# Stacked key and value projections, centred output weight, slots as counts; self-attention's first normalisation on ScalarE with a GpSimd bias

## The diff under test

- The context's 96 rows are three blocks of 32. They are laid out twice, as blocks (0, 1, 2, 1) and (0, 2, 0, 2), each filling 128 rows; the weights likewise. The "main" weight holds the three high blocks and the low part of block 1 below them, the "rest" weight the low parts only. A product is then one matmul of 128 rows, one of 96 rows (low context with high weight) and one of 64 rows, where two outputs share the rest, one on rows 0 to 63 and one on rows 64 to 127.
- The output weight's columns are centred once at the start, so that the output's mean is zero. VectorE now only multiplies it by `g_out`; ScalarE squares the output and sums it.
- `self_apply` (the first normalisation) goes from VectorE to ScalarE, with a bias that GpSimd computes.
- Slots are counted from each expert's first slot on, with fewer small VectorE operations; the load of W1 comes later; the idle matmuls before the experts are 62 and 6 where they were 58 and 0.

```diff
             def split_ctx(g):
...
                 pool.tensor_copy(ctxT_hi[:], ctxT[:]).then_inc(s["ctx_hi_set"], 1)
...
-                pool.tensor_tensor(ctxT_lo[:], ctxT[:], ctxT_hi[:].bitcast(F32), ALU.subtract).then_inc(s["ctxT_split"], 1)
+                pool.tensor_tensor(ctxT_lo[:], ctxT[0:C, 0], ctxT_hi[0:C, 0].bitcast(F32), ALU.subtract).then_inc(s["ctxT_split"], 1)
...
             def self_rstd(g):
 
                 pool.wait_ge(s["r1_var"], g + 1)
+                alone(pool)
+                pool.tensor_scalar(nm1[:], mv1[:, :, 0], -1.0, None, ALU.mult)
                 rsqrt(rs1[:], mv1[:, :, 1], lnt[:, 0, :]).then_inc(s["x1_rstd"], 1)
+                pool.wait_ge(s["x1_rstd"], g + 1)
+                alone(pool)
+                pool.tensor_tensor(nb1[:], nm1[:], rs1[:], ALU.mult).then_inc(s["x1_bias"], 1)
...
         def _(act):
...
+            def self_apply(g):
+
+                act.wait_ge(s["x1_bias"], g + 1)
+                wait(act, s["x1_saved"], g)
+                wait(act, s["r2_done"], GB * (g - 1) + 1)
+                for b in range(GB):
+                    last = nc.scalar.activation(x1[:, b, :], r1[:, b, :], ACT.Identity, scale=rs1[:, b:b + 1], bias=nb1[:, b:b + 1])
+                last.then_inc(s["x1_done"], 1)
...
+            def square_out(n):
+
+                act.wait_ge(s["out_scaled"], n)
+                wait(act, s["out_rstd"], n - 1)
+                nc.scalar.activation(squares[:], ps_w[:, W, 0:D], ACT.Square, accum_out=sq_o[:]).then_inc(s["out_var"], 1)
...
                         if not ahead:
                             exp_half(cnt, k, 0)
+                    if k == 3 and more(g):
+                        self_apply(g + 1)
+                    if q:
+                        square_out(GB * g + (k - 1))
                     if p:
                         keep_OT(cnt, 0)
...
         def _(dve):
...
-            def out_stats(g, k):
+            def centre_wout():
+
+                dve.wait_ge(s["wout_in"], 16)
+                chain.link(v.tensor_reduce(wmean[:], wout_sb[:], AX_X, ALU.add))
+                chain.link(v.tensor_scalar(wmean[:], wmean[:], -1.0 / D, None, ALU.mult))
+                v.tensor_tensor(wout_sb[:], wout_sb[:], wmean[:].unsqueeze(2).broadcast_to([128, H * E // 128, D]),
+                                ALU.add).then_inc(s["wout_set"], 1)
+
+            def out_scale(g, k):
 
                 dve.wait_ge(s["wout_done"], GB * g + (k - 1))
-                chain.link(v.bn_stats(st_o[:], ps_w[:, W, 0:D]))
-                alone(dve)
-                v.bn_aggr(mv_o[:], st_o[:]).then_inc(s["out_var"], 1)
-                dve.wait_ge(s["out_var"], GB * g + (k - 1))
-                v.scalar_tensor_tensor(centred[:], ps_w[:, W, 0:D], mv_o[:, 0:1], g_out_bc[:], ALU.subtract,
-                                       ALU.mult).then_inc(s["out_centred"], 1)
+                v.tensor_tensor(scaled[:], ps_w[:, W, 0:D], g_out_bc[:], ALU.mult).then_inc(s["out_scaled"], 1)
...
-                    if k == 3 and more(g):
-                        dve.wait_ge(s["x1_saved"], g + 1)
-                        self_apply(g + 1)
...
         def _(pe):
...
+            def keys_main(g, i, bank):
+
+                free(g, i, bank)
+                at, to = slice(2 * E * i, 2 * E * (i + 1)), bank(i)[:, 0:GB * S2]
+                mm(to, wk_main[:, at], ctxT_hi[:, 0].rearrange("p b j -> p (b j)"), start=True, stop=False)
+                mm(to, wk_main[0:C, at], ctxT_lo[:].rearrange("p b j -> p (b j)"), start=False, stop=False)
+
+            def keys_rest(i, bank):
+
+                rows = slice(64 * (i % 2), 64 * (i % 2 + 1))
+                mm(bank(i)[:, 0:GB * S2], wk_rest[rows, 2 * E * i:2 * E * (i + 1)],
+                   ctxT_hi[rows, 1].rearrange("p b j -> p (b j)"), start=False, stop=True).then_inc(s["a_done"], 1)
...
                     if i < HP:
-                        at = slice(2 * E * i, 2 * E * (i + 1))
-                        mm3(bank(i)[:, 0:GB * S2], (wk_hi[:, at], wk_lo[:, at]),
-                            (ctxT_hi[:].rearrange("p b j -> p (b j)"),
-                             ctxT_lo[:].rearrange("p b j -> p (b j)"))).then_inc(s["a_done"], 1)
+                        keys_main(g, i, bank)
+                        if i % 2 == 1:
+                            keys_rest(i - 1, bank)
+                            keys_rest(i, bank)
...
                         for j in range(2):
-                            last = mm3(ps_v[:S2, j, :], (ctxT_hi[:, k, :], ctxT_lo[:, k, :]),
-                                       (wv_hi[:, BANK * j:BANK * (j + 1)], wv_lo[:, BANK * j:BANK * (j + 1)]))
+                            mm(ps_v[:S2, j, :], ctxT_hi[:, 0, k, :], wv_main[:, BANK * j:BANK * (j + 1)], start=True, stop=False)
+                            mm(ps_v[:S2, j, :], ctxT_lo[:, k, :], wv_main[0:C, BANK * j:BANK * (j + 1)], start=False, stop=False)
+                        for j in range(2):
+                            rows = slice(64 * j, 64 * (j + 1))
+                            last = mm(ps_v[:S2, j, :], ctxT_hi[rows, 1, k, :], wv_rest[rows, BANK * j:BANK * (j + 1)],
+                                      start=False, stop=True)
```

More of the change, by code:

```diff
@@ L58 @@
 BANK = 512
+RB = 32
+BLOCK_ORDERS = (0, 1, 2, 1), (0, 2, 0, 2)
 DW = D + 3
@@ L62 @@
 TRING = 4
-assert CAP % SG == 0 and GPX % 2 == 1 and SKIP > TOKENS * K2
+assert C == 3 * RB and CAP % SG == 0 and GPX % 2 == 1 and SKIP > TOKENS * K2
 class Chain:
@@ L155, in decoder @@
         rs1, rn1 = sb("rs1", [T, GB]), sb("rn1", [T, 2, GB])
+        nm1, nb1 = sb("nm1", [T, GB]), sb("nb1", [T, GB])
         lnt = sb("lnt", [T, 3, GB])
@@ L186, in decoder @@
         picked = sb("picked", [T, GB, X], BF16)
[L187 to L191, removed]
+        dlt, ex, gate = sb("dlt", [T, GB]), sb("ex", [T, GB]), sb("gate", [T, GB])
+        pos, taken, limit = sb("pos", [T, GB, X]), sb("taken", [T, X]), sb("limit", [T, X])
+        at, over = sb("at", [T, 2, GB, X]), sb("over", [T, GB, X])
+        place = sb("place", [T, 2, GB])
         slot, slot_last = sb("slot", [T, 2, GB], I32), sb("slot_last", [T, 2, GB], I32)
-        result_row = sb("result_row", [T, 2, GB])
         s = {}
         for name in """self_in small_in causal_set wq_in wk_in wv_in wout_in ffn_in mask_in ident_set unused_set rows_set token_no zero_set consts setup_qk setup_done
-                       mask_set mask_lower null_set wq_scaled wq_his wq_split wk_his wk_split wv_split ctx_hi_set sel_set
+                       mask_set mask_lower null_set wq_scaled wq_his wq_split wk_rest_in wk_main_cast wk_main_set wk_rest_cast wk_rest_set wv_cast wv_set ctx_hi_set sel_set
                        x_in xT_in ctx_in xs_filled ys_filled x2_saved scattered
@@ L213, in eb @@
                 return early.enter_context(nc.sbuf_tensor(name, shape, dt))
+            wq_hi, wq_lo = eb("wq_hi", [D, H * E], F32R), eb("wq_lo", [D, H * E], F32R)
+            wk_main, wk_rest = eb("wk_main", [128, H * E], F32R), eb("wk_rest", [128, H * E], F32R)
             wqT_a, wkT_a = eb("wqT_a", [D, D]), eb("wkT_a", [D, D])
-            wq_f, wk_f, wv_f = eb("wq_f", [D, H * E]), eb("wk_f", [C, H * E]), eb("wv_f", [C, H * E])
+            wq_f, wk_f, wv_f = eb("wq_f", [D, H * E]), eb("wk_f", [128, 2, H * E]), eb("wv_f", [128, 2, H * E])
+        w1_all = sb("w1_all", [D, X, 2 * FI])
         xgT_hi, xgT_lo = sb("xgT_hi", [D, SG], F32R), sb("xgT_lo", [D, SG], F32R)
@@ L340, in flat_of, with ctx_of @@
                 return part.rearrange("o p n -> (o p) n")
+            def ctx_of(i):
+                part = ctxT_in[i:i + 1] if isinstance(i, int) else ctxT_in[bass.ds(i, 1)]
+                return part.rearrange("o p r n -> (o p) r n")
             def load_xT(g):
@@ L384, in _ @@
             group(NG - 2)
+            sp.wait_ge(s["a_done"], H * NG)
+            sp.dma_start(w1_all[:], w1.rearrange("e d f -> d e f")).then_inc(s["ffn_in"], 16)
             group(NG - 1)
@@ L479, in _ @@
             chain.link(pool.memset(zeros[:], 0.0))
-            chain.link(pool.memset(unused[:], 0.0))
-            pool.memset(taken[:], 0.0).then_inc(s["zero_set"], 1)
+            pool.memset(unused[:], 0.0).then_inc(s["zero_set"], 1)
             split_ctx(0)
@@ L492, in _, with rsqrt @@
                 chain.link(pool.memset(routed[:, j, :, D + 2], float(1 - j)))
+            chain.link(pool.tensor_scalar(taken[:], rev[:], -float(CAP), float(X * CAP), ALU.mult, ALU.add))
+            chain.link(pool.tensor_scalar(limit[:], rev[:], -float(CAP), float((X + 1) * CAP), ALU.mult, ALU.add))
             pool.memset(top[:], 0.0).then_inc(s["consts"], 1)
-            def rsqrt(dst, var, plus):
+            def rsqrt(dst, var, plus, of=1.0):
                 alone(pool)
-                chain.link(pool.tensor_scalar(plus, var, EPS, None, ALU.add))
+                chain.link(pool.tensor_scalar(plus, var, of, EPS, ALU.mult, ALU.add))
```

(109 more changed lines are left out.)

60 lines of the change are left out of this document (29 added, 31 removed).

## What the kernel has to compute

```python
x = layernorm(x + self_attn(x, Wq, Wk, Wv))            # one head of width 128, causal
q = (layer_norm(x) * g_norm) @ cross_Wq                # 16 heads of width 64
k, v = split(ctx @ cross_Wkv)                          # and one null key and value for each head
o = softmax(q k^T / 8, masked) @ v
x = layernorm(x + layer_norm(o @ cross_Wout) * g_out)
logits = x @ Wg.T                                      # 8 experts, top 2, capacity 2560 each
h = gelu(xe @ W1[:, :256]) * (xe @ W1[:, 256:])        # the tokens routed to each expert
x = layernorm(x + sum of gate * (h @ W2))              # tokens over the capacity are dropped
```

## The kernel as it stood

| | |
|---|---|
| time, median of 3 (range) | 1260.67 us (1258.01 to 1261.43) |
| profiled execution: time, span | 1259.79 us, 1257.8 us |
| TensorE matmul (PE) busy | 1160.7 us, 92% of the span |
| TensorE weight load (PEld) | 980.6 us, 78% |
| VectorE (DVE) | 951.2 us, 76% |
| GpSimd (POOL) | 734.5 us, 58% |
| ScalarE (ACT) | 714.5 us, 57% |
| chain that ended last | PE 69%, DVE 13%, issue 8%, POOL 5%, DMA 3%, ACT 2% |

### One profiled run, no edit

One profiled execution on the slowest core, in us unless ns is written; L12 is line 12 of the kernel. 1 busy time (PEld: TensorE's weight loads), 2 busy tenths in 40 slices (PEclk: granted clock), 3 DMA queues, 4 the chain that ended last, 5 costly groups with the idle time before them and its releaser, 6 DMA issues.

```text
span 1257.8 us, 28612 instructions
## 1 busy us (share of the span) xinstructions
PE 1160.7 (92%) x9880; PEld 980.6 (78%) x9880; DVE 951.2 (76%) x2200; ACT 714.5 (57%) x1134; POOL 734.5 (58%) x818
## 2 busy tenths in 40 slices
PE   6999999999999999999999999999998899999910
PEld 4888888888888888888888888888875588887810
DVE  3768787878778787878787877878786277776747
ACT  4666666666666666666666666666653133333316
POOL 5344475647464565647474646556566277777756
PEclk8999999999999999999999999999998899999965
DMA  7560210101010000101010101000001223332348
GB/s 250 215 182 26 74 42 13 42 15 35 17 31 25 23 29 18 38 10 44 17 35 13 35 17 31 25 23 21 5 22 37 64 88 102 91 90 79 95 139 278
DMA packets 62187, 76.62 MB, mean 61 GB/s; under 512 B 8538, under 2 KB 44387, under 8 KB 62144
## 3 DMA queue, kind: packets, MB, share of 16 engines
q1 hardware_dynamic: 52928, 59.06, 15.3%
q0 software_dynamic: 9216, 17.01, 4.1%
HBM read 35.73 MB, written 42.39 MB: 62 GB/s over the span
## 4 chain that ended last, share of the span: by engine, by line
PE 69%; DVE 13%; issue 8%; POOL 5%; DMA 3%; ACT 2%; DVEq 0%; POOLq 0%; ACTq 0%; SPq 0%
PE ps_work L1323 9%; PE ps_turned L1207 8%; PE ps_values L1309 8%; PE ps_scores L1295 6%; PE ps_values L1211 4%; PE ps_work L1211 3%; POOL result_rows L624 3%; PE ps_values L1213 3%; PE ps_values L1212 3%; PE ps_scores L1552 3%; PE ps_work L1213 3%; PE ps_work L1212 3%; PE ps_turned L1211 2%; PE ps_scores L1290 2%; PE ps_turned L1212 2%
## 5 line engine op out<-in xcount | busy, mean ns | idle before, releaser
L528 POOL TENSOR_TENSOR P<-P,rec 128x968 f32<-128x968 f32 x128 | 230.9, 1804 | 172.8 <-DVE rec L958 171.8
L946 DVE TENSOR_REDUCE top<-ps_scores 128x8 f32<-128x968 f32 x128 | 147.7, 1154 | 77.0 <-PE ps_scores L1295 73.7
L624 POOL DMA_INDIRECT result_rows<-kT,qT x160 | 157.3, 983 | 74.8 <-issue 47.6
L700 ACT ACTIVATE P<-shifted,rn 128x968 f32<-128x968 f32 x128 | 140.8, 1100 | 84.8 <-DVE shifted L949 84.5
L534 POOL DMA_INDIRECT routed_rows<-routed,slot x120 | 124.5, 1038 | 88.7 <-DVE slot L1005 55.3
L956 DVE TENSOR_REDUCE total<-P 128x8 f32<-128x968 f32 x128 | 147.9, 1156 | 28.9 <-ACT P L700 25.4
L949 DVE TENSOR_TENSOR shifted<-ps_scores,top 128x968 f32<-128x968 f32 x128 | 149.3, 1166 | 5.5
L1309 PE MATMUL ps_values<-PT,V 121*64 121x128 f32 x2048 | 143.4, 280 | 5.0 <-ACT PT L652 4.7
L1207 PE MATMUL ps_turned<-ident,P 128*121 128x128 f32 x1024 | 143.8, 283 | 1.9 <-POOL P L528 1.8
L652 ACT ACTIVATE PT<-ps_turned 121x1024 f32<-121x1024 f32 x128 | 130.3, 1018 | 19.8 <-PE ps_turned L1207 16.3
L1207 PEld LDWEIGHTS ps_turned<-ident,P 128*121 128x121 f32 x1024 | 121.6, 183 | 22.5 <-issue 18.3
(11 more groups left out here) (235 smaller groups left out, 2425.4 us busy)
## 6 DMA issues: line engine op xcount, KB each, us to landing
routed_rows<-unused SPq DMA_DIRECT2D x20, 524.0 KB, 6.6
qT<-routed_rows SPq DMA_DIRECT2D x40, 262.0 KB, 2.7
qT<-result_rows SPq DMA_DIRECT2D x16, 512.0 KB, 4.6
xT<-in_xT_dram SPq DMA_DIRECT2D x16, 256.0 KB, 2.6
x_raw<-in_x_dram SPq DMA_DIRECT2D x16, 256.0 KB, 2.7
result_rows<-zeros SPq DMA_DIRECT2D x8, 512.0 KB, 6.7
result_rows<-x SPq DMA_DIRECT2D x16, 256.0 KB, 2.3
out_dram<-P SPq DMA_DIRECT2D x16, 256.0 KB, 3.7
```

What stands on the lines that cost most here:

```text
L528: pool.tensor_tensor(part, part, rec[half][:].unsqueeze(2).broadcast_to([T, HH, KEYS]), ALU.mult).then_inc(s["probs_normed"], 1)
L624: pool.indirect_dma_start(out=ys_d, out_offset=bass.IndirectOffsetOnAxis(ap=xg[u % RING][:, r, D:D + 1].bitcast(I32), axis=0), in_=yg[u % ...
L700: nc.scalar.activation(P[k % 2][:, HH * half:HH * (half + 1), :].rearrange("p h j -> p (h j)"), shifted[half][:].rearrange("p b h j -> p ( ...
L946: chain.link(v.tensor_reduce(top[:], scores, AX_X, ALU.max))
```

## A guess before measuring

TensorE was taken to bound the sixteen groups. Stacking 29 us plus VectorE 5, less ScalarE 8 and the start 3, gave 23 us gained, so 1238 us, with a range of 1219 to 1255.

## On the chip

Slower: a run takes 3.3% more time than it did.

The changed kernel took 1300.38 us (median; 1298.77 to 1300.75) against 1259.34 us before: slower, ratio 1.0326, interval 1.0311 to 1.0341. That is 41 us more where 23 us less was forecast. The profiled execution's span is 1297.0 us. The mean granted clock of TensorE was 0.97 of full speed in both, so the clock isn't the cause.

A forecast was written before the change was run, and what follows sets the result against it.

The forecast's parts named there:

- The stacking: Key and value projections in the sixteen groups: paired 64-row matmuls cost one, six fall to five, 1.8 us a group, 29 us gained.
- VectorE's relief: Output statistics and first normalisation leave VectorE; TensorE waits less at step 1, 0.3 us a group, 5 us gained.
- ScalarE at step 3: Normalisation (some 1.2 us) and square (half a microsecond) delay the PT copy; partly won back, 0.5 us a group, 8 us lost.
- The start: Before the groups: larger context and weights to load and split, output weight to centre, about 3 us lost.
- The strongest way to the other side: 64-row matmuls don't overlap, ScalarE delays step 3 by 1 us in every group: about 1275 us; slower had chance 0.06.

## Afterwards

### Why the prediction was wrong

The main cause of the 41 us: two parts of the change each make the groups longer. With the normalisation put back on VectorE alone the kernel took 1276.2 us, 24.2 us less than the 1300.4 us of the change; with its 64-row matmuls made 128 rows high as well it took 1258.4 us, another 17.8 us less, which is the time before (1258.6 us in the same session). Undone together they take away the whole loss. What is left of the change (the centred output weight with its square, the slot counting, the later load) is worth nothing in sum: a group stays 0.25 us longer, the start is 2 us longer, and the end is 4 us shorter.

A group is 2.94 us longer in the changed kernel. Read from the step times of these kernels, 1.1 us of it is the 64-row matmuls, 0.80 us the normalisation in ScalarE's order at step 3, 0.79 us a collision of VectorE and GpSimd at step 2 that is gone when the normalisation is put back, and some 0.2 us the rest.

**The stacking (forecast: 29 us gained; measured: a loss).** The prediction said that two 64-row halves run side by side and cost one matmul, so that a set of six matmuls falls to five. The first part held: with each pair issued twice (one run, 1320.6 us), the second pair took 0.22 us, as one matmul of 128 rows does. The step that failed is the next one, that nothing else is paid: a set was to fall from six matmuls' time to five's, and it rose. The switch from 128 rows to 64 cost 0.19 us and the switch back another 0.19, and each set of six matmuls has one of each: 0.22 us gained, 0.38 lost. A set of key parts went from 1.30 to about 1.50 us. With 128-row rests and nothing else undone, steps 0 and 1 fell from 12.03 and 12.12 us back to 11.88 and 11.97, the figures of before.

A sign of the price stood in the trace of before. Its chain shows the first matmul of a 96-row projection behind the 64-row scores (505.96) and behind the weighted values with their 64 columns (538.07), each with a later one of the same projection (start us, us, what):

```profile
505.96 0.43 PE ps_values L1211
506.39 0.23 PE ps_values L1212
...
538.07 0.41 PE ps_turned L1211
...
538.70 0.21 PE ps_turned L1213
```

Each first one takes 0.2 us more. It could have been something else: no run took these places apart, and the first matmul at 530.34, behind the 128-row matmuls of the routing, takes 0.33 us, 0.1 more than those after it, without any such change. But 0.2 us is what the switch cost where it was measured. The score matmuls, from which the overlap was read, come sixteen in a row, so that row shows the halves at their best and no switch.

**VectorE's relief (forecast: 5 us gained; measured: none).** The prediction gave 0.3 us a group at step 1, as three operations on the output became one. VectorE's busy time did fall by 49 us, but step 1 got longer by 0.15 us. With the 64-row matmuls and the normalisation undone and this relief kept, it was 11.97 us, as before, and step 2 was 12.35 against 12.33. In the trace after, the mask of the self-attention scores waits 0.60 us for TensorE right behind the shorter operation, so the time became a wait:

```profile
533.80 0.69 DVE L928 TENSOR_TENSOR sS<-ps_work,causal 128x512 f32<-128x512 f32 x1 [0.60 <-PE ps_work L1263]
```

**ScalarE at step 3 (forecast: 0.5 us a group lost, 8 us; measured: 0.80 us a group, some 12 us).** The prediction put the normalisation and the square between the exponential and the copy of the transposed probabilities, which TensorE needs, and took off a part for VectorE's earlier delivery. The mechanism was right. The four activations of the normalisation took 1.63 us, not 1.2, and stood where the prediction had them; TensorE waited 0.72 us for it, and with the normalisation back on VectorE the step fell by 0.80 us. The term was mis-sized, by 0.3 us a group.

**The collision (not in the forecast; measured: 0.79 us a group).** The prediction moved the output's statistics from VectorE to ScalarE, said that at steps 0 to 2 the added work falls into ScalarE's idle time, and counted no new meeting of engines. VectorE's relief itself made one: the sums that GpSimd waits for at step 2 came 0.7 us earlier, and the output's reciprocal root, which had ended 0.61 us ahead of them, now ends 0.10 us behind them. So the residual on VectorE and the scaling of the probabilities on GpSimd are set off by the same event. GpSimd won by 40 ns, and the residual took 1.91 us where it had taken 0.31. The trace of before showed that such a meeting has a price: at step 3 the residual took 1.24 us, having started 0.70 us behind GpSimd's scaling. One added wait at step 2, which makes GpSimd come second, took 10.4 us off the changed kernel. Statistics back on VectorE ended it too (13.8 us less, 0.27 us a group of it at step 3), and so, unexpectedly, did the normalisation: about half of its 24.2 us is the collision, 0.79 of 1.59 us a group. That was luck of 0.1 us: in that kernel GpSimd starts 0.17 us after the root where it started 0.08, and VectorE 0.12 us after it as before. Why GpSimd starts later there stays open.

**The start (forecast: 3 us lost).** The prediction charged the larger loads and the centring. The first value projection began at 36.6 us, not 35.5, but with one wait added at step 2, behind this start, it began at 37.2, so 1 us isn't clear of the variation from trace to trace. The end gave 4 us back, which the prediction left out.

The parts overlap: undone one at a time, 64-row matmuls, normalisation and statistics give 12.6, 24.2 and 13.8 us, more than the 41 us, since two of them end the same collision; and the 128-row rest matmuls alone gain less than beside the normalisation (12.6 against 17.8 us), since TensorE then waits longer for ScalarE at step 3 (at most 0.9 us where it was 0.7) and for VectorE at step 2 (0.8 where it was 0.6).

The strongest way to the other side was named as halves that don't overlap, with 1 us of ScalarE at step 3, for 1275 us. The sign of its outcome came about, but not its cause: the halves overlap, and the stacking lost by the switches.

### What to carry to other kernels

Before packing a few matmuls into half the rows, look in the trace for the first matmul behind each change of tile height and price both switches: sixteen 64-row matmuls in a row took 0.89 us where sixteen of 128 rows took 1.80, but a single pair that saved 0.22 us paid 0.38 us here. When an operation is moved to another engine, or taken off one, ask which two engines are now set off at once, and look whether one operation has two lengths in the trace of before (here 0.31 and 1.24 us). An engine that is busy only 57% of the time (ScalarE before) still has steps without a gap, and these are the ones that count.

### What the runs showed of the hardware

- A change between 128-row and 64-row matmuls cost 0.19 us each way: the next weight load started only about when the matmuls ahead ended (idle 0.35 and 0.23 us on the weight-load side), while loads between matmuls of 128 and 96 rows ran under the matmul before. The Trainium skill, page "TensorEngine Tiling (Array Packing)", section "Key Properties", says: "Changing tiling mode (not just tile) drains the TensorE". The traces agree, with these idle times; the price of 0.19 us is theirs.
- A VectorE operation with two inputs in SBUF was held by a GpSimd operation of the same kind that had started first, until that one was through: in the eight traces here every residual that started behind GpSimd's scaling, by 0.04 to 1.6 us, ended 0.14 to 0.15 us after it, and took from 1.91 down to 0.37 us. In the other order, with the residual 50 ns ahead, the residual took its usual 0.35 us and the scaling 1.96 us in place of 1.80. The Trainium skill, page "SBUF — State Buffer", section "Who interferes with whom", states that such a VectorE operation contends with a GpSimd operation that reads SBUF, and that issue order decides who blocks. Both orders were seen here, with 40 to 50 ns between them.
- A wait that was added made the kernel 10.4 us faster, as it fixed that order.
